# A transformer block with routed experts: a new opening, routing of sixteen tiles inside the attention, and a tail that works on pairs of tiles

## What was changed

The opening loads the first rows of the next batch element and the value bias early, loads every later tile of rows one step ahead into the other buffer, waits before the first projection for the value bias alone, and gives the six first projections banks of their own. The tail has eight tiles in place of nine. Sixteen tiles (lot 0) are routed within steps 25 to 27 of the attention, and their rows read back and scattered in four rounds of four in the steps that follow. After the attention, eight tiles (lot 1) are routed and scattered from the row buffers, and the last eight are finished in pairs and routed in three parts of two, four and two tiles, each scattered after its routing. The running counts of the experts go over to GpSimd for the lots, and a second matmul in the same bank adds them. The bias of the output projection, times its gate, is added to x ahead of the tail by GpSimd. The last z is copied in two halves, so that the first pair of the tail can begin from the low one. The constants of the routing are made in the opening.

```diff
+ROOM = 400
 HS = 8
...
+TAIL = TPB
 T0 = NT - TAIL
...
-GROUPS = [(0, 1)] + [(1 + 2 * k, 2) for k in range(TPB // 2)]
-
-LOTS = [(0, 2 * TPB), (2 * TPB, 3 * TPB), (3 * TPB, NT)]
+GROUPS = [(2 * k, 2) for k in range(TPB // 2)]
+
+
+SETTLED = [(0, 2), (2, 4), (6, 2)]
+
+
+LOTS = [(0, 2 * TPB), (2 * TPB, 3 * TPB)]
+PICK, RANK = (B - 1) * PAIRS + 1, (B - 1) * PAIRS + 2
+ROUNDS, LEAD = 4, 4
...
-    (2, 0, 4, (0, 1), ("late", "att", "proj", "ln", "post")),
-    (3, 0, 4, (0, 1), ("late", "att", "proj", "post")),
+    (2, 0, 3, (0, 1), ("late", "att", "proj", "ln", "post")),
+    (2, 3, 4, (0, 1), ("late", "att", "proj", "ln", "post")),
+    (3, 0, 1, (0, 1), ("late", "att", "proj", "post")),
+    (3, 1, 2, (0, 1), ("late", "att", "proj", "post")),
+    (3, 2, 3, (0, 1), ("late", "att", "proj", "post")),
+    (3, 3, 4, (0, 1), ("late", "att", "proj", "post")),
     (4, 0, 1, (0,), ("late", "att", "post")),
-    (4, 0, 1, (1,), ("late",)),
...
+            sp.dma_start(xln[:, 0, :], x_d[TPB]).then_inc(xln_in[0], 16)
+            sp.dma_start(bvB[:, :], bv_d.broadcast_to([P, PAIRS * P])).then_inc(bv_in, 16)
+            sp.wait_ge(s["wsplit"], ONE + 1)
+            sp.dma_start(W[:, :], wqk_d[1]).then_inc(w_in, 16)
...
-            sp.dma_start(bvB[:, :], bv_d.broadcast_to([P, PAIRS * P])).then_inc(const_in, 16)
...
-                sp.dma_start(th[:, 1:TAIL, D:2 * D], x_d[T0 + 1:NT].rearrange("t p d -> p t d")).then_inc(tail_x, 16)
+                sp.wait_ge(lead_sent, 16 * LEAD * ROUNDS)
+                sp.dma_start(th[:, :, D:2 * D], x_d[T0:NT].rearrange("t p d -> p t d")).then_inc(tail_x, 16)
...
-                if st.has("ln"):
+                if st.has("ln") and not at_step(st, (B - 1) * PAIRS - 2):
+
                     sp.wait_ge(s["xn"], st.n("xn"))
                     settle(sp, sp_passed)
-                    sp.dma_start(xln[:, st.pp, :], x_d[(st.b + 1) * TPB + st.i]).then_inc(xln_in[st.pp], 16)
+                    sp.dma_start(xln[:, 1 - st.pp, :], x_d[(st.b + 1) * TPB + st.i + 1]).then_inc(xln_in[1 - st.pp], 16)
...
+                    for k in range(2):
+                        t = LEAD * n + LEAD // 2 * k
+                        sp.dma_start(lead[k][:, :, 0:2 * D], xh_s[t:t + LEAD // 2].rearrange("t p d -> p t d")).then_inc(lead_in, 16)
...
-            sp.dma_start(xh_s[T0], th[:, 0, 0:2 * D]).then_inc(tail_out, 16)
-            sp.dma_start(out_d[T0], th[:, 0, D:2 * D]).then_inc(tail_out, 16)
-            sp.wait_ge(tail_out, 32)
-            with sp.Fori(1, LOTS[-1][0] // HS) as j:
-                for k in range(HS):
-                    sp.wait_ge(scattered[k], 16 * j)
-                    settle(sp, sp_passed)
-                    sp.dma_start(hs[:, k, 0:2 * D], xh_s[HS * j + k]).then_inc(hs_in[k], 16)
+            sp.dma_start(out_d[T0:T0 + 2].rearrange("t p d -> p t d"), th[:, 0:2, D:2 * D]).then_inc(tail_out, 16)
             for k in range(2, NW):
                 load_expert(sp, k, k)
-            sp.wait_ge(tail_h2, len(GROUPS))
-            sp.dma_start(out_d[T0 + 1:NT].rearrange("t p d -> p t d"), th[:, 1:TAIL, D:2 * D]).then_inc(tail_out, 16)
+            for n, (u0, size) in enumerate(GROUPS[1:], 1):
+                sp.wait_ge(tail_h2, n + 1)
+                sp.dma_start(out_d[T0 + u0:T0 + u0 + size].rearrange("t p d -> p t d"),
+                             th[:, u0:u0 + size, D:2 * D]).then_inc(tail_out, 16)
...
             pe.wait_ge(wide_lo, 1)
-            pe.wait_ge(const_in, 64)
...
+                if n == 0:
+                    for h in range(2):
+                        pe.wait_ge(exp_done[h], TOTAL["expd"])
+                    pe.wait_ge(zs_low, 1)
+                if n == len(GROUPS) // 2:
+                    pe.wait_ge(s["zevac"], TOTAL["zevac"])
+                for u in range(u0, u0 + size):
+                    bank = SC[u // 4][:, u % 4 * D:(u % 4 + 1) * D]
+                    for c in range(PAIRS):
+                        z = [zA[:, c % 4, :], zB[:, c % 4, :]][c // 4] if c < PAIRS - 1 else zs
+                        last = pe.matmul(bank, z[:, u * P:(u + 1) * P], woT[:, c, :], start=(c == 0), stop=(c == PAIRS - 1))
...
-                    bank = aux(which)
+                    if opens(st):
+                        bank = first_bank[(kind, half)]
+                        used[which] += 1
+                        if (kind, half) == ("v", 0):
+                            pe.wait_ge(mod_rows, 5)
+                    else:
+                        bank = aux(which)
...
-                    if st.has("late") and v == 0:
+                    if st.has("late") and st.has("att") and v == 0:
                         weigh(LATE)
...
+                    if v == 1 and at_step(st, RANK):
+                        pe.wait_ge(s["zevac"], st.of("zevac", 1))
+                        lot_ranks(0, Z)
+                    if not st.has("att") and st.has("late") and v == 2:
+                        weigh(LATE)
+                        project_out(0)
...
+            project_out(1)
+            turn(0)
+            pe.wait_ge(auxa_free, TOTAL["auxa"])
+            pe.wait_ge(auxb_free, TOTAL["auxb"])
+            lot_ranks(1, XA)
+            project_out(2)
+            gate(0)
+            turn(1)
+            project_out(3)
+            gate(1)
             ranks(0)
-            project_out(0)
-            project_out(1)
-            project_out(2)
-            gate_logits(0)
-            project_out(3)
-            gate_logits(1)
+            turn(2)
+            gate(2)
+            turn(3)
+            gate(3)
             ranks(1)
-            project_out(4)
-            gate_logits(2)
-            gate_logits(3)
-            gate_logits(4)
             ranks(2)
...
+                        if not st.has("att"):
+                            act.wait_ge(s["pv"], st.n("pv"))
+                            act.wait_ge(z_out, 16 * (st.g - 1))
+                            act.activation(zs[:, 0:HALF], Z[:, 0:HALF], ACT.Copy).then_inc(zs_low, 1)
                         act.wait_ge(s["pv"], st.of("pv", 1))
                         act.wait_ge(z_out, 16 * (st.g - 1))
-                        act.activation(zs[:, :], Z[:, :], ACT.Copy).then_inc(s["zevac"], 1)
+                        if st.has("att"):
+                            act.activation(zs[:, :], Z[:, :], ACT.Copy).then_inc(s["zevac"], 1)
+                        else:
+                            act.activation(zs[:, HALF:S], Z[:, HALF:S], ACT.Copy).then_inc(s["zevac"], 1)
...
             dve.wait_ge(mod_mm, 3)
-            dve.tensor_copy(taken[:, SB - 2, :], raw[:, SB - 2, :]).then_inc(mod_rows, 1)
-            dve.tensor_scalar(taken[:, CB - 2, :], raw[:, CB - 2, :], 1.0, None, ALU.add).then_inc(mod_rows, 1)
-            dve.tensor_scalar(sgn[:, 0, :, :], gate_in, 0.0, 2.0, ALU.is_ge, ALU.mult).then_inc(setup, 1)
-            dve.wait_ge(setup, 3)
-            dve.tensor_scalar(sgn[:, 0, :, :], sgn[:, 0, :, :], -1.0, None, ALU.add).then_inc(setup, 1)
-            dve.tensor_scalar(sgn[:, 1, :, :], gate_in, -1.0, 0.25, ALU.mult, ALU.max).then_inc(setup, 1)
-            dve.wait_ge(setup, 5)
-            dve.scalar_tensor_tensor(sgn[:, 1, :, :], gate_in, 0.25, sgn[:, 1, :, :], ALU.max, ALU.max).then_inc(setup, 1)
-            dve.wait_ge(setup, 6)
-            dve.tensor_tensor(gate_out, sgn[:, 0, :, :], sgn[:, 1, :, :], ALU.mult).then_inc(mod_rows, 1)
-
             for half, tiles in enumerate(halves):
                 dve.wait_ge(wide_ss, half + 1)
                 dve.tensor_scalar(wms[:, tiles], wss[:, tiles], 1.0 / D, RMS_EPS, ALU.mult, ALU.add).then_inc(wide_ms, 1)
+                if half == 0:
+                    dve.tensor_copy(taken[:, SB - 2, :], raw[:, SB - 2, :]).then_inc(mod_rows, 1)
+                    dve.tensor_scalar(taken[:, CB - 2, :], raw[:, CB - 2, :], 1.0, None, ALU.add).then_inc(mod_rows, 1)
             for half in range(2):
                 dve.wait_ge(wide_rr, half + 1)
                 for t in range(half * TPB // 2, (half + 1) * TPB // 2):
                     last = dve.tensor_scalar(hw[:, t, :], hw[:, t, :], wrr[:, t:t + 1], None, ALU.mult)
                 last.then_inc(wide_hn, 1)
+            dve.tensor_scalar(sgn[:, 0, :, :], gate_in, 0.0, 2.0, ALU.is_ge, ALU.mult).then_inc(setup, 1)
+            dve.wait_ge(setup, 3)
+            dve.tensor_scalar(sgn[:, 0, :, :], sgn[:, 0, :, :], -1.0, None, ALU.add).then_inc(setup, 1)
             for half in range(2):
                 cols = slice(half * HALF, (half + 1) * HALF)
                 dve.wait_ge(wide_hi, half + 1)
                 dve.tensor_tensor(hTl[:, 0, :, cols], SC[half][:, :].rearrange("p (c t) -> p c t", c=NC),
                                   hTh[:, 0, :, cols].bitcast(F32), ALU.subtract).then_inc(wide_lo, 1)
+                if half == 0:
+                    dve.tensor_scalar(sgn[:, 1, :, :], gate_in, -1.0, 0.25, ALU.mult, ALU.max).then_inc(setup, 1)
+            dve.wait_ge(setup, 5)
```

(157 more changed lines are left out.)

356 lines of the change are left out of this document (208 added, 148 removed).

## What the kernel has to compute

```python
# x: [4, 1024, 256] float32; 16 heads of 64; 16 experts, hidden 1024, 256 rows each
mod = (silu(c) @ wmod).reshape(4, 6, 1, 256)        # sa, ca, ga, sb, cb, gb
ga, gb = signs of ga, gb times max(abs, 0.25)
h = layernorm(x) * (1 + ca) + sa
normed = h * rsqrt(mean(h * h) + EPS)
q, k, v = normed @ W_qkv.T + b_qkv, split by heads
attn = softmax(causal(q k^T), axis=-2)              # over the queries
x = x + ga * ((attn @ v) @ W_o.T + b_o)
h = layernorm(x) * (1 + cb) + sb
score = softmax(h @ Wg + bg); gate = max(score); idx = argmax(score)
pos = running count of the tokens of the same expert; keep = pos < 256
y[e] = relu(buf[e] @ W1[e] + b1[e]) @ W2[e] + b2[e]   # buf: kept rows by expert
out = x + gb * where(keep, y[idx, pos] * gate, 0)
```

## The kernel as it stood

| | before |
|---|---|
| median of 3 runs, us | 1364.98 |
| profiled execution: its own time / its span, us | 1365.12 / 1363.4 |
| mean granted TensorE clock, share of full speed | 0.947 |
| TensorE busy in the span | 1216.0 us (89%) |
| VectorE / ScalarE / GpSimd busy | 64% / 44% / 24% |
| TensorE busy, 0 to 43 us (opening) | 18.09 us, clock 0.84 |
| TensorE busy, 174 to 237 us (steps with no post) | 54.47 us, clock 0.92 |
| TensorE busy, 423 to 485 us (steps with post and ln) | 60.16 us, clock 1.00 |
| TensorE busy, 851 to 911 us (steps with post, no ln) | 59.14 us, clock 1.00 |
| TensorE busy, 1050 to 1139 us (tail) | 49.09 us, clock 0.72 |

### Profiler output for the unedited kernel

One profiled execution on the slowest core, in us unless ns is written; L12 is line 12 of the kernel. 1 busy time (PEld: TensorE's weight loads), 2 busy tenths in 40 slices (PEclk: granted clock), 3 DMA queues, 4 the chain that ended last, 5 costly groups with the idle time before them and its releaser, 6 DMA issues.

```text
span 1363.4 us, 24690 instructions
## 1 busy us (share of the span) xinstructions
PE 1216.0 (89%) x7514; PEld 859.2 (63%) x7514; DVE 871.3 (64%) x2195; ACT 602.4 (44%) x1403; POOL 326.2 (24%) x488
## 2 busy tenths in 40 slices
PE   4588888888999999999999999999997926999995
PEld 1355555555666666666666666666664826999994
DVE  6356556665676666766676666666665653777774
ACT  2245555555555555555555555555453012333230
POOL 3121111221222233232222222221221541111111
PEclk8798989988999999999999999999998957999998
DMA  5311111111212212122212212121126963577640
GB/s 180 143 67 59 67 58 66 58 36 54 71 55 70 81 58 73 63 85 66 69 54 69 77 55 70 65 82 54 62 66 216 324 211 142 199 240 236 202 169 17
DMA packets 100152, 139.31 MB, mean 102 GB/s; under 512 B 9980, under 2 KB 71294, under 8 KB 99968
## 3 DMA queue, kind: packets, MB, share of 16 engines
q1 hardware_dynamic: 91536, 113.55, 25.3%
q10 hardware_dynamic: 4464, 16.25, 2.9%
q0 software_dynamic: 4096, 8.82, 1.7%
HBM read 94.50 MB, written 48.00 MB: 105 GB/s over the span
## 4 chain that ended last, share of the span: by engine, by line
PE 67%; issue 11%; ACT 6%; DMA 5%; DVE 5%; POOL 3%; SPq 2%; DVEq 0%; ACTq 0%; POOLq 0%
PE SC L700 17%; PE Z L718 15%; PE Z L869 8%; PE SC L842 7%; ACT E L904 5%; PE XA L672 5%; PE XA L750 4%; PE XA L682 3%; PE XB L682 3%; DMA xln<-in_x 3%; PE XB L672 2%; POOL Wvl L1431 1%; PE XB L737 1%; DMA out<-th 1%; DVE nm L1127 1%
## 5 line engine op out<-in xcount | busy, mean ns | idle before, releaser
L904 ACT ACTIVATE E<-SC,nm 128x512 f32<-128x512 f32 (+7 forms) x512 | 375.1, 739 | 428.7 <-DVE nm L1127 428.7
L1127 DVE CUSTOM_DVE_ANT_0 SC<-SC,mask 128x512 f32<-128x512 f32 (+7 forms) x512 | 376.0, 786 | 208.1 <-PE SC L700 206.8
L700 PE MATMUL SC<-XQ,XK 64*128 64x512 f32 (+3 forms) x2304 | 271.6, 368 | 56.0 <-ACT E L904 54.7
L700 PEld LDWEIGHTS SC<-XQ,XK 64*128 64x128 f32 x2304 | 188.9, 192 | 155.9 <-issue 139.0
L718 PE MATMUL Z<-E,vs 128*64 128x512 f32 (+3 forms) x1536 | 271.9, 496 | 3.0 <-DVE vs L1105 3.0
L718 PEld LDWEIGHTS Z<-E,vs 128*64 128x64 f32 x1536 | 100.4, 138 | 140.9 <-issue 128.2
L869 PE MATMUL Z<-W,hh 128*128 128x256 f32 x512 | 113.2, 379 | 2.3 <-issue 2.3
L869 PEld LDWEIGHTS Z<-W,hh 128*128 128x128 f32 x512 | 96.0, 190 | 15.1 <-issue 2.7
L904 ACT ACTIVATION_READ_ACCUMULATOR E<-SC,nm 128x1 f32 x512 | 101.1, 198 | 0.0
L750 PE MATMUL XA<-woT,zt 128*128 128x256 f32 x368 | 85.6, 386 | 0.0
L982 ACT ACTIVATE hh<-SC,b1t 128x256 f32<-128x256 f32 x64 | 26.8, 471 | 120.1 <-PE SC L842 120.1
(11 more groups left out here) (199 smaller groups left out, 1992.4 us busy)
## 6 DMA issues: line engine op xcount, KB each, us to landing
W<-in_w SPq DMA_DIRECT2D x32, 1024.0 KB, 7.7
z_s<-zs ACTq DMA_DIRECT2D x31, 512.0 KB, 2.6
zt<-z_s SPq DMA_DIRECT2D x24, 512.0 KB, 3.7
W<-in_wqk SPq DMA_DIRECT2D x33, 257.0 KB, 2.7
slots_s<-zt SPq DMA_DIRECT2D x16, 520.0 KB, 3.9
xb<-slots_s SPq DMA_DIRECT2D x16, 520.0 KB, 3.7
xb<-xh_s SPq DMA_DIRECT2D x24, 256.0 KB, 4.5
Wv<-in_wv SPq DMA_DIRECT2D x17, 256.0 KB, 2.6
```

Of the source, the lines that this page charges most:

```text
L700: last = pe.matmul(SC[h][:, at:at + z - a], XK[rows, ap, kp, lo:lo + P], XQ[rows, ap, qp, a:z], start=(t == 0), stop=(t == 2))
L904: act.activation(E[:, h, EOFF[kb]:EOFF[kb + 1]], SC[h][:, at:at + S - lo], ACT.Exp, bias=nm[:, h, kb:kb + 1], scale=-1.0, accum_out=rs[:, ...
L1127: dve.tensor_tensor_reduce(SC[h][:, at:at + S - lo], SC[h][:, at:at + S - lo], mask[:, 0:S - lo], 1.0, BIG, ALU.add, ALU.min, nm[:, h, kb: ...
```

## A guess before measuring

The prediction took most of the span as bound by TensorE in attention, with chains of small operations setting the two ends; 11 + 10 - 3 + 28 = 46 us gained gave 1319 us, range 1306 to 1336.

## Timing with the edit

New time over old: 0.9752, so faster.

The kernel after takes 1330.66 us (median of four runs, 1329.49 to 1330.97) against 1364.08 us before (four runs, 1362.3 to 1366.86): a ratio of 0.9752 (95% interval 0.9733 to 0.977). It is 33.4 us faster, and 11.7 us above the forecast. The profiled run took 1330.97 us, its span is 1329.2 us.

The account below looks back on a forecast made before the run.

Parts of the forecast that it names:

- Opening: Start of the kernel: early rows, one small load awaited, separate banks, gate signs moved; first scores about 11 us sooner.
- Rows ahead: Attention: VectorE's 3.0 us stand at the rows of x, given back in the first four or five pairs; 10 us gained.
- Routing inside the attention: Attention steps: sixteen tiles of routing now run in VectorE and GpSimd there; 3 us lost.
- Tail: From first routing operation to first expert matmul: 90 us falls to about 62 us with eight tiles left; 28 us gained.
- The shorter end: Last routing to first expert matmul: two scatters instead of eight take about 7 us out of 18 us.
- The way to the other side: Attention and tail: routing delays exponentials, TensorE idles 3 us in ten steps, tail keeps 90 us; about 1375 us, slower 0.02.

## Looking back

### Why the prediction was right or wrong

The forecast was 1319 us, the measured time 1330.66: 33.4 us of gain instead of 46. The kernel is faster mainly for two parts of the change: the new opening and the rows of x loaded one step ahead. Put into the kernel before by themselves, without any of the routing or the tail, they gave 1338.5 us (ratio 0.9812), 26.5 of the 33.4 us. Moving the routing into the attention and rebuilding the tail netted only about 7 to 8 us, because two stalls that the new code brought with it took 13.5 us back: in one step of the attention TensorE waited for reads queued behind the read-back of routed rows, and in the tail for two banks that it did not yet need. With both taken out, the kernel took 1318.0 us.

- **Opening, forecast 11 us, measured 16.0: right mechanism, too small.** The first statistics of the rows came 11.15 us sooner: VectorE's wait of 8.08 us for these rows is gone, and with the gate signs out of the way of the norm it reaches them 3.1 us earlier still. What the term left without a price, though the forecast names it, were the separate banks for the six projections: three idle times of TensorE at shared banks, 5.9 us, are gone, and the way from the statistics to the first scores shrank from 14.0 to 9.1 us. With the early reads alone put back to their old place, that way stayed short (9.35 us) and the kernel took 1349.1 us.
- **Rows ahead, forecast 10 us, measured 10.7: the size partly by luck.** The forecast had only the first four or five pairs of steps give back the 3 us that VectorE stood at the rows (which would be 12 to 15 us by its own factors, not 10). In fact the first eight steps, four pairs, gave back 6.4 us of 11.9 us of such waits, and the next thirteen 4.3 of 19.8: less in the early steps than forecast, and something in the later ones too. With the rows loaded in their own step again, VectorE's waits for them were back (11.4 us in eight steps) and the kernel lost 10.1 us (1341.7 us).
- **Routing inside the attention, forecast 3 us lost, measured 8.5: the step that failed.** The steps with the routing's work on VectorE and GpSimd cost 1.3 us, less than forecast. The rest was one step of 37.32 us instead of 30.11. The forecast priced the routing as work on two engines and left out the queue that issues the loads: the read-back of the next rows waited in it for four scatters, and the reads of z and x that TensorE needed next stood behind that wait and shared the transfers with the read-back. With only the order of these reads exchanged, the step took 30.11 us again and the kernel 1322.5 us.
- **Tail, forecast 28 us gained, measured 16.9: the term that was mis-sized most.** The forecast took the four pairs at VectorE's own pace, about 26 us, as if TensorE's projections were always there in time. Two waits for small banks, left in TensorE's program ahead of the second pair, held it until the last logits of the attention had been read; the second norm came 15.6 us behind the first. With these two waits taken out it was 8.4, and the kernel took 1323.0 us; the tail's gain became 24.2 us. The rest of the miss, about 4 us, was not isolated by a run. In the trace the very first norm of the tail waits 5.3 us for its pair's projection, with and without the two waits, and the forecast had no term for that. The shorter end, which the forecast put at 7 us for two scatters in place of eight, came as forecast: from the last routing operation to the experts it takes 11.6 us instead of 18.9, with three scatters in between.
- **The way to the other side** (routing delays each later step, TensorE idles 3 us in each of ten steps, the tail keeps its 90 us) did not come about. The two steps behind the stalled one take 30.06 and 29.51 us; before, they took 30.05 and 29.49. What it had right is that scatters on GpSimd can hold up TensorE; but they did so once, through the queue of the loads.

With both stalls taken out the kernel took 1318.0 us, which is about the forecast. The forecast's sum was thus close for a kernel without the two stalls, in part because its short opening (5 us too low) and its long tail gain (about 4 us too high) cancel.

### What to carry to other kernels

When work with waits is added to a stage, go through every in-order queue it enters, the one that issues loads too, and ask what independent transfer now stands behind the new wait: here two reads behind a wait for scatters, and behind the transfers that the wait let go, cost 7.2 us in one step, and exchanging their order gave it back. When code moves between stages, look for waits that were written for the old order: two waits for banks, needed only by a later matmul, cost 7.2 us in the tail. And price a stage by the slower of its engines, not by the one that was the bottleneck before.

### What the runs showed of the hardware

A short stall of TensorE cost 36 to 43% more than its idle time, as the work behind it ran at a lower clock. After 5.05 us of idle time in the attention, sixteen matmuls took 5.90 us instead of 3.72, at a mean granted clock of 0.62; after 4.97 us in the tail, eight matmuls took 3.75 us instead of 1.97, with the clock at 0.50 (1.2 GHz). With the idle time gone, by another order of reads or without the bank waits, the clock was 1.00 in the same places.
